# Turning z2 on VectorE and by way of DRAM instead of on TensorE, in a graph-attention layer

**Profile.** How to read it: one execution, slowest core, us unless ns; L and a number is a source line. 1 busy time by engine, 2 the same in 40 slices (tenths; PEclk the granted TensorE clock), 3 DMA queues, 4 the chain that set the end, 5 groups by cost and what they waited for, 6 DMA issues and landing times.

```text
span 953.8 us, 12642 instructions
## 1 busy us (share of the span) xinstructions
PE 942.8 (99%) x4368; PEld 783.6 (82%) x4368; DVE 672.4 (70%) x1264; ACT 356.3 (37%) x618; POOL 198.5 (21%) x508
## 2 busy tenths in 40 slices
PE   9999999999999999999999999999999999999996
PEld 6888887788888888888888888888888888898885
DVE  6988868976676676676676576577577576476758
ACT  4555445432433333333343343243343243343322
POOL 3111100211211221221221221221221221222132
PEclk9999999999999999999999999999999999999999
DMA  9789632345433435433435434435433334343321
GB/s 283 193 195 229 175 108 78 88 106 105 113 103 94 121 95 113 112 96 100 117 94 116 111 94 105 111 94 116 111 95 105 111 94 94 89 111 95 95 62 44
DMA packets 139551, 108.97 MB, mean 114 GB/s; under 512 B 10336, under 2 KB 113632, under 8 KB 139488
## 3 DMA queue, kind: packets, MB, share of 16 engines
q1 hardware_dynamic: 102720, 62.42, 22.3%
q0 software_dynamic: 35904, 44.31, 21.5%
q10 hardware_dynamic: 864, 1.44, 0.8%
HBM read 101.32 MB, written 6.83 MB: 113 GB/s over the span
## 4 chain that ended last, share of the span: by engine, by line
PE 93%; DVE 3%; issue 2%; POOL 1%; ACT 1%; DVEq 0%; POOLq 0%; ACTq 0%
PE bank L570 15%; PE bank L572 15%; PE bank L571 15%; PE bank L595 13%; PE bank L596 13%; PE bank L619 4%; PE bank L620 4%; PE bank L621 4%; PE bank L581 2%; PE bank L582 2%; PE bank L614 1%; PE bank L553 1%; POOL scratch L331 1%; DVE product L713 1%; PE bank L607 0%
## 5 line engine op out<-in xcount | busy, mean ns | idle before, releaser
L570 PE MATMUL bank<-e_hi,x_hi 128*128 128x512 f32 (+1 forms) x728 | 273.2, 375 | 1.4 <-DVE e_lo L749 1.1
L572 PE MATMUL bank<-e_lo,x_hi 128*128 128x512 f32 (+1 forms) x728 | 272.4, 374 | 0.0
L571 PE MATMUL bank<-e_hi,x_lo 128*128 128x512 f32 (+1 forms) x728 | 272.3, 374 | 0.0
L391 ACT ACTIVATE e_hi<-u,c_col 128x512 fp32r<-128x512 f32 (+1 forms) x182 | 126.1, 693 | 328.5 <-DVE u L737 217.5
L344 POOL DMA_DIRECT2D adj_r<-adj_t_dram x180 | 103.7, 577 | 660.9 <-PE bank L596 545.6
L595 PE MATMUL bank<-x_hi,adj_r 128*128 128x512 f32 x572 | 224.9, 393 | 0.0
L596 PE MATMUL bank<-x_lo,adj_r 128*128 128x512 f32 x572 | 223.0, 390 | 0.0
L749 DVE SCALAR_TENSOR_TENSOR e_lo<-u,c_col,e_hi 128x512 fp32r<-128x512 f32 (+1 forms) x182 | 129.9, 714 | 50.8 <-ACT e_hi L391 41.5
L570 PEld LDWEIGHTS bank<-e_hi,x_hi 128*128 128x128 f32 x728 | 137.0, 188 | 27.4 <-DVE e_lo L749 1.9
L571 PEld LDWEIGHTS bank<-e_hi,x_lo 128*128 128x128 f32 x728 | 137.0, 188 | 24.9
L572 PEld LDWEIGHTS bank<-e_lo,x_hi 128*128 128x128 f32 x728 | 137.0, 188 | 24.6
(11 more groups left out here) (119 smaller groups left out, 839.2 us busy)
## 6 DMA issues: line engine op xcount, KB each, us to landing
adj_r<-adj_t_dram POOLq DMA_DIRECT2D x158, 256.0 KB, 3.1
adj<-adj_t_dram SPq DMA_DIRECT2D x156, 256.0 KB, 3.1
out_dram<-y SPq DMA_DIRECT2D x24, 256.0 KB, 3.8
z1s<-x_dram SPq DMA_DIRECT2D x14, 256.0 KB, 6.0
adj<-adj_t_dram SPq DMA_DIRECT2D x26, 128.0 KB, 2.4
adj_r<-adj_t_dram POOLq DMA_DIRECT2D x22, 128.0 KB, 2.6
z2s<-x_dram SPq DMA_DIRECT2D x6, 256.0 KB, 8.3
y<-x_dram SPq DMA_DIRECT2D x6, 256.0 KB, 5.3
```

The source lines that it names most:

```text
L391: nc.scalar.activation(e_hi[g % E_RING][:, 0:cols(b)], u[g % U_RING][:, 0:cols(b)], ACT.Copy, scale=c_col[:, j:j + 1]).then_inc(e_hi_ready, 1)
L570: nc.tensor.matmul(z1[k][:, 0:n], x_hi[:, j, kk], e_hi[s][:, 0:n], start=(j == 0), stop=False)
L571: nc.tensor.matmul(z1[k][:, 0:n], x_lo[:, j, kk], e_hi[s][:, 0:n], start=False, stop=False)
L572: ins = nc.tensor.matmul(z1[k][:, 0:n], x_hi[:, j, kk], e_lo[s][:, 0:n], start=False, stop=(j == TILES - 1))
```

**Timings so far.**

- median time: 956.12 us
- profiled execution: own time: 955.64 us
- profiled execution: span: 953.8 us
- TensorE matmul busy: 942.8 us (99%)
- VectorE busy: 672.4 us (70%)
- ScalarE busy: 356.3 us (37%)
- GpSimd busy: 198.5 us (21%)
- mean granted TensorE clock: 0.999

**Computes.**

```python
def gnn(x, adj, W_sa, a_sa, W_gcnb, b_gcnb, Wa, ba, Wb, bb):
    type_sum = adj @ x                                    # used by both gates
    attn_a = sigmoid(concatenate([type_sum, x], 1) @ Wa.T + ba)
    attn_b = sigmoid(concatenate([type_sum, x], 1) @ Wb.T + bb)
    h = x @ W_sa
    s_left, s_right = h @ a_sa[0, :512], h @ a_sa[0, 512:]
    scores = s_left[:, None] + s_right[None, :]
    e = where(adj != 0, exp(-leaky_relu(scores, 0.01)), 0.0)
    attn = e / (sum(e, axis=1, keepdims=True) + 1e-05)
    x_a = attn @ h
    x_b = adj @ (x @ W_gcnb) + b_gcnb
    return sigmoid(attn_a * x_a + attn_b * x_b)

out = layernorm(x + gnn(x, adj, ...))                     # eps 1e-5
```

**Modification.** For the tiles 0 to 22 the four transposes on TensorE are left out. VectorE turns the tile's z2 rows in place in blocks of 32 x 32 (`turn_blocks`, at i = 0 of the tile's quarter); one transfer writes the 256 KB to DRAM (`save_blocks`), and four transfers, one for each 32 destination partitions, read it back in pieces of 32 elements (128 bytes) into a new tile `z2t`, in which it stands as `turned` did (`move_blocks`, at i = 2). The last three tiles are turned on TensorE as before. TensorE no longer waits for `zt_lo` at the start of a quarter for tiles below 23. `z2t` takes the room of one buffer of `adj_r`, whose ring goes from four to three. EARLY_L goes from 9 to 11, so that the left scores of tiles 9 and 10 are taken in block 0, at steps j = 6 and 7; and the x halves of the gates of tiles 0, 1 and 2 are all taken in block 0, at j = 14, 17 and 20, where before only that of tile 0 was, at j = 22.

```diff
--- before.py
+++ after.py
@@ -21,8 +21,8 @@
 E_RING = 3
 U_RING = 2
 ADJ_RING = 3
-ADJ_R_RING = 4
-EARLY_L = 9
+ADJ_R_RING = 3
+EARLY_L = 11
 WARM = 8
 
 
@@ -47,6 +47,8 @@
     for _j in range(TILES):
         _n = AHEAD + len([n for n in FIRST_AFTER if n is not None])
         FIRST_AFTER.append(None if _j in REST or _n >= TILES else _n)
+
+    EARLY_GATES = (14, 17, 20)
     assert TILES == 26 and D == 4 * P and WIDE * P == 512 and WIDE == CHUNK
 
     def width(b):
@@ -114,6 +116,7 @@
         u = [sb(f"u{s}", [P, WIDE * P]) for s in range(U_RING)]
         adj = [sb(f"adj{s}", [P, WIDE, P]) for s in range(ADJ_RING)]
         adj_r = [sb(f"adj_r{s}", [P, CHUNK, P], F32R) for s in range(ADJ_R_RING)]
+        z2t = sb("z2t", [P, KT, 4, 32])
         l_row = sb("l_row", [P, WIDE * P])
         esum = sb("esum", [P, WIDE * P])
         x_row = sb("x_row", [P, D])
@@ -142,6 +145,7 @@
         scratch = sb("scratch", [P, 16])
         last_stats = sb("last_stats", [P, 2, 6])
         last_m = [sb(f"last_m{n}", [P, 8]) for n in range(2)]
+        z2_dram = nc.dram_tensor("z2_blocks", (2, P, D), F32, kind="Internal").ap()
         l_dram = nc.dram_tensor("l_rows", (BLOCKS, WIDE, P), F32, kind="Internal").ap()
 
 
@@ -178,6 +182,7 @@
         gate_exp, gate_sum, gates_ready = sem("gate_exp"), sem("gate_sum"), sem("gates_ready")
         row_up_ready, den_ready, denoms, inverses, alpha_ready = (
             sem(n) for n in ("row_up_ready", "den_ready", "denoms", "inverses", "alpha_ready"))
+        blocks_turned, z2_saved, z2_moved = sem("blocks_turned"), sem("z2_saved"), sem("z2_moved")
         turn_done, zt_hi_ready, zt_lo_ready, proj_done = (
             sem(n) for n in ("turn_done", "zt_hi_ready", "zt_lo_ready", "proj_done"))
         p1_scaled, bias_added, u_ready, tanh_ready, y_steps, stats_ready = (
@@ -211,6 +216,9 @@
         last_y = {LAST - 1: z1s[:, 0, :], LAST: z1s[:, 1, :]}
         last_x = {LAST - 1: z1s[:, 2, :], LAST: z1s[:, 3, :]}
         HALVES = (slice(0, D // 2), slice(D // 2, D))
+
+        MOVED = LAST - 2
+        MOVES = 16 * 4
         last_p2 = (bank[3], bank[0])
 
 
@@ -241,6 +249,19 @@
             def store(t):
                 sp.wait_ge(y_ready, t + 1)
                 sp.dma_start(out[t], y[:, t % 2, :]).then_inc(stored[t % 2], 16)
+
+            def save_blocks(t):
+                sp.wait_ge(blocks_turned, t + 1)
+                since(sp, z2_moved, MOVES * (t - 1))
+                sp.dma_start(z2_dram[t % 2], z2s[:, t % 2, :]).then_inc(z2_saved, 16)
+
+            def move_blocks(t):
+                sp.wait_ge(z2_saved, 16 * (t + 1))
+                since(sp, zt_lo_ready, 2 * t)
+                for m in range(4):
+                    sp.dma_start(z2t[32 * m:32 * m + 32, :, :, :],
+                                 z2_dram[t % 2].rearrange("(a d) (k m i) -> m d k a i", a=4, k=KT, m=4)[m]) \
+                        .then_inc(z2_moved, 16)
 
             sp.dma_start(a_col[:, :, :], a_sa).then_inc(a_loaded, 16)
             for k in range(KT):
@@ -278,6 +299,10 @@
             for b, q, t, i, j, chunks in places():
                 if j is not None:
                     load_adj(b * TILES + j + ADJ_RING)
+                if i == 0 and t < MOVED:
+                    save_blocks(t)
+                if i == 2 and t < MOVED:
+                    move_blocks(t)
                 if i == 2 and t >= 2:
                     store(t - 2)
                 if i == 3 and q == 3 and b < LASTB:
@@ -408,7 +433,10 @@
 
             def copy_z2(n):
                 act.wait_ge(adj_r_used, sums_done(n))
-                since(act, turn_done, n - 1)
+                if 2 <= n < MOVED + 2:
+                    act.wait_ge(z2_saved, 16 * (n - 1))
+                elif n >= 2:
+                    act.wait_ge(turn_done, n - MOVED - 1)
                 since(act, z_dots, 2 * (n - 1))
                 if n < 2:
                     act.wait_ge(lo_ready, PIECES - 4)
@@ -440,9 +468,14 @@
                     .then_inc(p1_scaled, 1)
 
             def z2_hi(t):
-                act.wait_ge(turn_done, t + 1)
                 act.wait_ge(proj_done, 2 * t + 1)
-                nc.scalar.copy(zt_hi[:, :, :].rearrange("p k i -> p (k i)"), turned[:, :]).then_inc(zt_hi_ready, 1)
+                if t < MOVED:
+                    act.wait_ge(z2_moved, MOVES * (t + 1))
+                    source = z2t[:, :, :, :].rearrange("p k a i -> p (k a i)")
+                else:
+                    act.wait_ge(turn_done, t - MOVED + 1)
+                    source = turned[:, :]
+                nc.scalar.copy(zt_hi[:, :, :].rearrange("p k i -> p (k i)"), source).then_inc(zt_hi_ready, 1)
 
             def tanh_half(t):
                 act.wait_ge(u_ready, t + 1)
@@ -519,7 +552,7 @@
             scale_p1(LAST - 2, proj)
             z2_hi(LAST - 2)
             gate_exps(LAST - 1)
-            act.wait_ge(turn_done, LAST)
+            act.wait_ge(turn_done, 2)
             act.wait_ge(proj_done, 2 * (LAST - 2) + 2)
             nc.scalar.copy(zt_hi[:, :, :].rearrange("p k i -> p (k i)"), turned[:, :]).then_inc(zt_hi_ready, 1)
             tanh_half(LAST - 2)
@@ -531,7 +564,7 @@
             act.wait_ge(u_ready, LAST)
             nc.scalar.activation(last_y[LAST - 1], last_y[LAST - 1], ACT.Tanh, scale=0.5).then_inc(tanh_ready, 1)
             copy_z2(LAST)
-            act.wait_ge(turn_done, LAST + 1)
+            act.wait_ge(turn_done, 3)
             nc.scalar.copy(e_hi[2][:, :], z2[0][:, :]).then_inc(zt_hi_ready, 1)
             gate_exps(LAST)
             act.wait_ge(proj_done, LAST_Z1[LAST])
@@ -663,11 +696,10 @@
 
             pe.wait_ge(ident_ready, 1)
             for b, q, t, i, j, chunks in places():
-                if i == 0:
-                    since(pe, zt_lo_ready, 2 * t)
+                if i == 0 and q == 0 and b > 1:
+                    pe.wait_ge(denoms, b)
+                if i == 0 and t >= MOVED:
                     turn(t, turned)
-                    if q == 0 and b > 1:
-                        pe.wait_ge(denoms, b)
                 for c in chunks:
                     sum_z2(chunk_number(t + 2, c))
                 if j == TILES - 2 and b < LASTB:
@@ -804,9 +836,16 @@
                 nc.vector.tensor_tensor(zt_lo[:, :, :], z1s[:, :, q * P:(q + 1) * P], zt_hi[:, :, :].bitcast(F32),
                                         ALU.subtract).then_inc(zt_lo_ready, 1)
 
+            def turn_blocks(t):
+
+                dve.wait_ge(z2_copied, t + 1)
+                dve.wait_ge(z_dots, 2 * t + 2)
+                nc.vector.transpose(z2s[:, t % 2, :], z2s[:, t % 2, :]).then_inc(blocks_turned, 1)
+
             def z2_lo(t):
                 dve.wait_ge(zt_hi_ready, 2 * t + 2)
-                nc.vector.tensor_tensor(zt_lo[:, :, :].rearrange("p k i -> p (k i)"), turned[:, :],
+                source = z2t[:, :, :, :].rearrange("p k a i -> p (k a i)") if t < MOVED else turned[:, :]
+                nc.vector.tensor_tensor(zt_lo[:, :, :].rearrange("p k i -> p (k i)"), source,
                                         zt_hi[:, :, :].rearrange("p k i -> p (k i)").bitcast(F32),
                                         ALU.subtract).then_inc(zt_lo_ready, 1)
 
@@ -914,10 +953,10 @@
                     right(j + 3)
                 if WIDE <= j + 3 < EARLY_L:
                     left(j + 3, stage[(j + 3) % STAGES])
-                if j == TILES - 4:
+                if j in EARLY_GATES:
                     dve.wait_ge(vectors, 16 * 4)
                     dve.wait_ge(l_spread, WIDE)
-                    gate_parts(0)
+                    gate_parts(EARLY_GATES.index(j))
             gate_dots(0)
 
             for b, q, t, i, j, chunks in places():
@@ -926,6 +965,8 @@
                 if i == 0:
                     if t >= 1:
                         z2_lo(t - 1)
+                    if t < MOVED:
+                        turn_blocks(t)
                     if q == 0:
                         denominators(b - 1)
                 if i == 1:
@@ -940,7 +981,8 @@
                             nc.vector.tensor_tensor(lo, z1[k][:, 0:2 * P], hi.bitcast(F32), ALU.subtract) \
                                 .then_inc(z1_lo_ready, 1)
                 if i == 2:
-                    gate_parts(t + 1)
+                    if t + 1 >= len(EARLY_GATES):
+                        gate_parts(t + 1)
                     make_gates(t)
                 if i == 3:
                     z1_lo(t)
```

**Predicted.** TensorE was taken to set the time, busy 942.8 of 953.8 us at the full granted clock. 956.1 - 10.4 (turns) - 2.3 (waits) + 1.0 (adj_r waiting) = 944.4 us, range 941.0 to 950.0 us.

**Outcome.** Faster: a run takes 1.2% less time than it did.

The changed kernel takes 944.08 us (median of 4 runs, 943.78 to 944.34) against 956.07 us of the kernel before beside it (median of 4, 955.66 to 956.33): ratio 0.9875, 95% interval 0.9858 to 0.9892. That is 12.0 us less. The profiled execution took 943.78 us, its span is 942.0 us.

What follows compares the result with a forecast made beforehand.

Steps and rivals of the forecast that it cites:

- The turn in TensorE's stream: TensorE, four transposes of a tile: about 0.45 us beyond three matmul pitches of 0.23 us; 10.4 us for twenty-three turns.
- The waits at the start of block 1: TensorE idle 1.1 us and 1.0 us in two 5 us stretches, VectorE near full; 2.3 us go, smaller gaps included.
- The smaller ring: Three adj_r buffers: fourth and fifth chunk asked for one use later, DMA engines 94% busy; 1 us of waiting allowed.
- VectorE in block 0: VectorE gets about 6 us more in block 0, but runs ahead of TensorE there.
- the block turns: Block turn on VectorE, with 30% of that engine free, should be hidden.
- the round trip: The turned tile's way to DRAM and back, some four steps, should be hidden.
- The way to the other side: 128-byte transfers delay adjacency loads, VectorE's mask late, TensorE waits some 0.7 us in 23 quarters: 960 us; slower given 0.05.

**Why the prediction was right.**

The forecast was 944.4 us, the 956.1 us of before less 10.4 us of transposes, less 2.3 us of waits, plus 1.0 us for a smaller ring of buffers; 944.08 us was measured. The main cause of the gain is what it said: TensorE is the limit, and the four transposes of each of 23 tiles no longer pass through it. With transposes that nobody reads put back into the changed kernel it took 954.5 us, which is 10.5 of the 12.0 us, and every middle block was again 142.51 us long instead of 140.58 us.

**The turn in TensorE's stream.** Said: about 0.45 us for the four of a tile, read as the surplus over three pitches (the time from one matmul's start to the next, 0.23 us in a full stream), 10.4 us in all. Measured: 0.48 us by the length of the blocks, 11.1 us in all. The busy time that the profile gives for four transposes, 0.60 us, would have made 13.8 us: what counts here is by how much the following matmuls start later. The few hundredths that were missed lie in the pitch, which is nearer 0.227 than 0.23 us, and behind the third matmul, where the reading stopped.

**The waits at the start of block 1.** Said: 2.3 us go, through VectorE's lighter quarters and because no quarter opens with a wait for zt_lo, the low part of the tile projected last. The waits of 1.1 and 1.0 us that it named went. The first went with VectorE's load; the second went with either of the two reasons alone, so there they overlap. The left scores and gate halves moved into block 0 alone made the kernel before 2.9 us faster; taking them back from the changed kernel cost 1.1 us. The term missed a wait that the change itself makes: at the head of block 1 VectorE's block turn of tile 0, 0.70 us, stands ahead of the mask that ScalarE's copy of z1 is queued behind, and TensorE's wait for that copy grew from 0.33 to 1.67 us. With that one block turn moved one step later the kernel took 942.9 us, 1.2 us less, and the wait was 0.8 us; why the rest of it is longer than before isn't shown. Net of this wait block 1 gained 1.4 us beside its turns, not 2.3 us.

**The smaller ring, three buffers instead of four.** Said: 1 us of waiting for the fourth and fifth chunk of the adjacency matrix at the start. Measured: a wait of 0.22 us for the fourth, at 19.2 us, and none for the fifth. Three buffers alone on the kernel before gave 956.42 against 955.92 us, which is within the uncertainty. So the place was right and the allowance was not too small; how much of it is real can't be told, since the start varied by more than 1 us between the profiled executions.

**VectorE in block 0, the block turns and the round trip, all said to be hidden.** Right but for one turn. The block turn of tile 0 was not hidden: it is the one that cost 1.2 us at the head of block 1. VectorE is 27% idle over the whole run, but it was busy for 4.45 of 5 us there, and the mask was needed at once. VectorE is busy 56.6 instead of 50.9 us between 60 and 120 us, and TensorE has no gap there. In the middle blocks TensorE has none either, though each quarter has a block turn, a save that lands in 3.6 us and four transfers that land in 3.3 us.

**The way to the other side.** Said: the four transfers of a tile hold up the adjacency loads behind them, 960 us. It didn't happen. But the queue has less room than that: with the four transfers made twice the kernel took 955.05 us. The adjacency loads, asked for three ahead, still landed in 3.2 us. What came late was the 2 KB row of left scores, whose save is queued behind the transfers once a block; TensorE waited for it at five ends of blocks, 5.1 us in all.

The turns gave 0.7 us more than the sum had, and the waits 0.9 us less, so these two errors cancelled; the start and the end of the run make up the rest. The agreement to 0.3 us is luck; the mechanism and its size to about 1 us are not.

**What to carry to other kernels.**

Where TensorE is full, price what leaves it by the pitch of its stream or the length of a repeated stage, not by busy time, and then ask what the replacement stands in front of on the engine and the queue that it moves to. One operation of 0.7 us at the head of a block made half of a wait of 1.7 us, and one step later it made none. A transfer that is issued early enough for its own use can still delay a small one behind it in its queue; look for the transfer with the least reserve, not for the largest.

**What the runs showed of the hardware.**

- A block turn of 128x512 float32 on VectorE took 0.70 us (23 of them, 702 to 705 ns), as long as the subtraction beside it (0.69 us). The Trainium skill, "VectorE: DVE Perf Modes", section "The three transpose paths", says that VectorE turns blocks of 32x32 only and calls that useful for some layouts and useless for others. The trace agrees on the blocks, since the kernel has to place them by DMA; it also shows that the placing can be hidden, with 64 KB in pieces of 128 bytes landing in 3.3 us.
- Pieces of 128 bytes took little of the DMA engines each, yet more for their bytes: the queue of SyncE went from 102,720 packets at 22.3% to 154,608 at 28.6% of 16 engines' span, which works out at 17 ns of one engine for each added packet (of 233 bytes in the mean, saves included) against 33 ns for each of the packets of before (608 bytes in the mean). With the 128-byte transfers made twice the queue had 203,184 packets at 32.5%, about 13 ns for each packet added (124 bytes in the mean). These are estimates from the shares on the pages.
- The store of the 2 KB of left scores, from a layout of one column a tile, landed in 8.2 us at the median of the changed kernel, where a load of 256 KB landed in 3.2 us:

```profile
l_rows<-l_col SPq DMA_DIRECT2D x5, 2.0 KB, 8.2
```

- A wait of TensorE cost more than its listed idle time: in the kernel before, 1.12 us of idle at 145 us was 1.38 us of lost stream. The idle time is counted from the end that the profile gives the matmul ahead, 0.39 us behind its start, where the next would have started after 0.23 us; and the second matmul behind the wait came 0.11 us late too.
- With the four transfers of each tile made twice, TensorE waited 1.0 us at 663 us and ran eight matmuls of one column from 664.4 us; from 666.4 us its matmuls went at half the rate. The windows of that run (the granted clock is the third number from the end):

```profile
655.00:665.00 10.00, 8.98 (x44) 7.23 (x42) 6.53 (x13) 2.13 (x4) 1.24 (x3) 1.00 0.55 97
665.00:670.00 5.00, 5.00 (x19) 4.04 (x19) 4.01 (x7) 1.79 (x3) 0.00 (x0) 0.66 0.40 119
670.00:675.00 5.00, 5.00 (x24) 4.14 (x23) 1.09 (x2) 1.82 (x3) 0.25 (x1) 1.00 0.10 28
```

  The pitch of the matmuls was 0.43 instead of 0.23 us from 666.4 to 669.4 us, which is the level of 1.2 GHz in place of 2.4 GHz, and cost about 1.4 us in that stretch. It stood behind one of the five waits of 0.6 to 1.7 us; why that one isn't shown.
